# One single-core kernel of four fused layers: all steps of its hand-written plan in a new order

### What does this kernel compute?

```python
# x: (4, 256, 512) float32
x = x + attn_a(layernorm(x), Wqkv, bqkv, Wo, bo)   # one head of 128, softmax over 256 keys
x = x + ffn(layernorm(x))                          # x @ W.T + bias, W unpacked from int4: (w_int - zero) * scale
x = x + attn_b(layernorm(x), wq, wk, wv, wo)       # 32 heads of 16, rotary embedding, causal softmax
x = x + ffn(layernorm(x))                          # the same weights again
```

### Which lines change?

No step is added, removed or computed otherwise, and no function is edited: the only edit is the order of the list `PLAN`. The new list is one in which a planner keeps two-operand SBUF work of VectorE and of GpSimd from overlapping, and in which transfers queue behind one another. Within SyncE the order of the loads among themselves stays as it was; the loads of the fourth weight ("ww", 3) and of the rotary table now stand behind three of the four "QM" steps, of which ("QM", 3) waits for the last "QA". Within TensorE, VectorE, ScalarE and GpSimd the steps change places from the start to the end. The diff below is cut to the start, to the region around the first rotary step ("RO", 0), and to the end.

```diff
 PLAN = [
-    ("D", "wqkv", 1), ("QH", 1), ("QL", 1), ("D", "wqkv", 0), ("QH", 0), ("QL", 0), ("D", "xt", 0, 0), ("KP", 10),
-    ("XH", 0, 0), ("D", "xt", 1, 0), ("D", "wqkv", 2), ("XH", 1, 0), ("QH", 2), ("XL", 0, 0), ("QA", 0, 1, 0),
-    ("XL", 1, 0), ("QA", 0, 0, 0), ("QA", 1, 1, 0), ("QL", 2), ("D", "wqkv", 3), ("QH", 3), ("QL", 3), ("CS",),
-    ("D", "xt", 0, 1), ("XH", 0, 1), ("XL", 0, 1), ("D", "x", 0, 1), ("LN", 1, 0, 1), ("D", "x", 0, 0), ("LN", 1, 0, 0),
-    ("RS", 1, 0), ("QA", 0, 0, 1), ("D", "xt", 0, 2), ("QA", 0, 1, 1), ("XH", 0, 2), ("XL", 0, 2), ("D", "xt", 0, 3),
-    ("XH", 0, 3), ("QA", 0, 0, 2), ("D", "x", 1, 1), ("XL", 0, 3), ("QA", 0, 0, 3), ("D", "bqkv"), ("BC",),
...
-    ("D", "xt", 3, 0), ("XH", 3, 0), ("WT", 1), ("WC", 1), ("WD", 0, 1), ("D", "x", 3, 0), ("WT", 0), ("WL", 1, 0),
...
-    ("QA", 3, 0, 0), ("WL", 0, 1), ("OC", 1), ("WA", 1, 0), ("WA", 1, 1), ("LN", 3, 0, 0), ("EC", 2), ("XH", 3, 1),
-    ("XL", 3, 1), ("D", "ww", 3), ("WH", 1, 1), ("OA", 2), ("OC", 2), ("AI", 1), ("WD", 1, 0), ("D", "table"),
-    ("QA", 3, 1, 0), ("WH", 2, 1), ("RS", 3, 0), ("NO", 3, 0, 1), ("WD", 1, 1), ("LN", 2, 1, 1), ("WL", 1, 1),
-    ("QA", 3, 1, 1), ("QE", 3, 1), ("QA", 3, 0, 1), ("Z", 3, 0), ("QE", 3, 0), ("NO", 3, 0, 0), ("QM", 2), ("AI", 2),
-    ("T", 3, 0, 1), ("T", 3, 0, 0), ("QT", 3), ("WA", 2, 0), ("WA", 2, 1), ("TH", 3, 0, 1), ("TL", 3, 0, 1), ("QC", 3),
-    ("SA", 3), ("WL", 0, 0), ("TH", 3, 0, 0), ("LN", 2, 1, 0), ("RS", 2, 1), ("NO", 2, 1, 0), ("QM", 3),
-    ("TL", 3, 0, 0), ("PJ", 0, 0), ("PJ", 0, 1), ("QM", 0), ("PJ", 1, 0), ("AM", 3), ("AE", 3), ("ET", 3), ("WD", 2, 1),
-    ("LN", 2, 2, 1), ("RO", 0), ("BA", 1, 2, 0), ("NO", 2, 1, 1), ("T", 2, 1, 1), ("WL", 2, 1), ("WD", 2, 0),
-    ("LN", 2, 2, 0), ("T", 2, 1, 0), ("PJ", 1, 1), ("EC", 3), ("RO", 1), ("PJ", 2, 0), ("TH", 2, 1, 0), ("TL", 2, 1, 0),
...
-    ("DL", 3, 0, 1), ("WO", 3, 0, 0), ("TH", 4, 2, 1), ("WO", 3, 0, 1), ("DL", 3, 1, 0), ("DH", 3, 1, 1),
-    ("TL", 4, 2, 1), ("OD", 3, 0), ("LN", 4, 3, 0), ("NO", 4, 3, 0), ("DL", 3, 1, 1), ("WO", 3, 1, 0), ("WO", 3, 1, 1),
-    ("BA", 4, 2, 1), ("FS", 4, 2, 1), ("OD", 3, 1), ("RS", 4, 3, 0), ("BA", 4, 3, 0), ("T", 4, 3, 0), ("TH", 4, 3, 0),
-    ("F", 4, 2, 1), ("LN", 4, 3, 1), ("TL", 4, 3, 0), ("F", 4, 3, 0, 0), ("RW", 4, 3, 0), ("FS", 4, 3, 0),
-    ("RS", 4, 3, 1), ("FD", 4, 2, 1), ("NO", 4, 3, 1), ("RW", 4, 3, 1), ("FD", 4, 3, 0, 0), ("OS", 3, 0, 0),
-    ("OS", 1, 1), ("T", 4, 3, 1), ("OS", 2, 1), ("TH", 4, 3, 1), ("TL", 4, 3, 1), ("F", 4, 3, 0, 1), ("F", 4, 3, 1, 0),
-    ("F", 4, 3, 1, 1), ("BA", 4, 3, 1), ("FS", 4, 3, 1), ("FD", 4, 3, 0, 1), ("OS", 3, 0, 1), ("FD", 4, 3, 1, 0),
-    ("OS", 3, 1, 0), ("FD", 4, 3, 1, 1), ("OS", 3, 1, 1),
...
+    ("D", "wqkv", 1), ("D", "wqkv", 0), ("D", "xt", 0, 0), ("KP", 10), ("D", "xt", 1, 0), ("D", "wqkv", 2),
+    ("D", "wqkv", 3), ("QH", 1), ("D", "xt", 0, 1), ("QH", 0), ("QL", 1), ("D", "x", 0, 1), ("QL", 0),
+    ("D", "x", 0, 0), ("D", "xt", 0, 2), ("D", "xt", 0, 3), ("D", "x", 1, 1), ("D", "bqkv"), ("XH", 0, 0),
+    ("D", "x", 1, 0), ("XL", 0, 0), ("D", "wo1"), ("XH", 1, 0), ("QA", 0, 1, 0), ("D", "xt", 1, 1), ("QA", 0, 0, 0),
+    ("XL", 1, 0), ("D", "bias_o"), ("XH", 0, 1), ("D", "x", 2, 1), ("QA", 1, 1, 0), ("XL", 0, 1), ("D", "xt", 2, 1),
+    ("QH", 2), ("D", "x", 2, 0), ("QH", 3), ("D", "xt", 2, 0), ("QL", 2), ("XH", 0, 2), ("D", "q"), ("QL", 3),
+    ("QA", 0, 0, 1), ("D", "ww", 1), ("LN", 1, 0, 1), ("XH", 0, 3), ("D", "xt", 3, 0), ("CS",), ("LN", 1, 0, 0),
+    ("D", "x", 3, 0), ("D", "zs"), ("XL", 0, 2), ("RS", 1, 0), ("XL", 0, 3), ("QA", 0, 1, 1), ("LN", 1, 1, 0),
+    ("CE",), ("D", "x", 3, 1), ("QA", 0, 0, 2), ("XH", 1, 1), ("D", "ww", 2), ("QS",), ("LN", 1, 1, 1),
...
+    ("QA", 0, 0, 3), ("BC",), ("D", "bias_f"), ("Z", 0, 0), ("QA", 0, 1, 2), ("D", "ww", 0), ("Z", 0, 1),
+    ("RS", 1, 1), ("QE", 0, 0), ("QA", 0, 1, 3), ("D", "xt", 3, 1), ("BM",), ("QE", 0, 1), ("XL", 1, 1), ("QT", 0),
...
+    ("FD", 2, 0, 0), ("WH", 0, 1), ("F", 2, 0, 1), ("BA", 1, 1, 0), ("Z", 3, 1), ("AM", 2), ("OC", 1), ("WL", 0, 0),
+    ("LN", 3, 0, 0), ("AE", 2), ("WA", 1, 0), ("FD", 2, 0, 1), ("XH", 3, 1), ("WA", 1, 1), ("WH", 2, 1),
+    ("LN", 3, 0, 1), ("QA", 3, 0, 0), ("BA", 1, 2, 1), ("WH", 1, 1), ("AI", 1), ("WD", 1, 0), ("QA", 3, 1, 0),
+    ("RS", 3, 0), ("WH", 2, 0), ("XL", 3, 1), ("AI", 2), ("ET", 2), ("LN", 2, 1, 0), ("Z", 3, 0), ("QA", 3, 1, 1),
+    ("WL", 1, 1), ("NO", 3, 0, 1), ("WD", 1, 1), ("EC", 2), ("QA", 3, 0, 1), ("QE", 3, 1), ("NO", 3, 0, 0), ("OA", 2),
+    ("QE", 3, 0), ("QM", 3), ("WL", 0, 1), ("T", 3, 0, 1), ("LN", 2, 1, 1), ("OC", 2), ("T", 3, 0, 0), ("QM", 0),
+    ("QT", 3), ("TH", 3, 0, 0), ("WA", 2, 0), ("TH", 3, 0, 1), ("D", "ww", 3), ("QC", 3), ("RS", 2, 1),
+    ("D", "table"), ("TL", 3, 0, 1), ("WA", 2, 1), ("TL", 3, 0, 0), ("SA", 3), ("WD", 2, 0), ("WL", 2, 1),
+    ("NO", 2, 1, 0), ("PJ", 0, 0), ("AM", 3), ("AE", 3), ("PJ", 0, 1), ("NO", 2, 1, 1), ("BA", 2, 1, 0), ("ET", 3),
+    ("RO", 0), ("BA", 2, 1, 1), ("T", 2, 1, 1), ("T", 2, 1, 0), ("PJ", 1, 0), ("TH", 2, 1, 0), ("RP", 0),
+    ("TL", 2, 1, 0), ("LN", 2, 2, 0), ("PJ", 1, 1), ("PJ", 2, 0), ("WL", 2, 0), ("P1", 0), ("RO", 1), ("TH", 2, 1, 1),
+    ("WH", 3, 1), ("WD", 2, 1), ("PJ", 2, 1), ("EC", 3), ("TL", 2, 1, 1), ("R1", 0), ("LN", 2, 2, 1), ("F", 2, 1, 1),
...
+    ("NX", 14), ("EX", 15, 1), ("NB", 14), ("F", 4, 2, 0), ("FS", 4, 2, 1), ("FD", 4, 1, 1), ("TH", 4, 2, 1),
+    ("MK", 15, 1), ("DH", 3, 0, 0), ("DH", 3, 1, 0), ("PV", 15, 0), ("DL", 3, 0, 0), ("OS", 1, 1), ("PV", 15, 1),
+    ("DL", 3, 1, 0), ("OS", 0, 0), ("NA", 15), ("WO", 3, 0, 0), ("NX", 15), ("NB", 15), ("DH", 3, 0, 1),
+    ("DH", 3, 1, 1), ("DL", 3, 0, 1), ("DL", 3, 1, 1), ("WO", 3, 0, 1), ("TL", 4, 2, 1), ("WO", 3, 1, 0),
+    ("OD", 3, 0), ("LN", 4, 3, 0), ("FD", 4, 2, 0), ("NO", 4, 3, 0), ("RS", 4, 3, 0), ("WO", 3, 1, 1), ("T", 4, 3, 0),
+    ("OD", 3, 1), ("OS", 2, 0), ("F", 4, 2, 1), ("RW", 4, 3, 0), ("TH", 4, 3, 0), ("BA", 4, 3, 0), ("LN", 4, 3, 1),
+    ("TL", 4, 3, 0), ("NO", 4, 3, 1), ("RS", 4, 3, 1), ("FS", 4, 3, 0), ("T", 4, 3, 1), ("FD", 4, 2, 1),
+    ("F", 4, 3, 0, 0), ("TH", 4, 3, 1), ("RW", 4, 3, 1), ("BA", 4, 3, 1), ("F", 4, 3, 0, 1), ("TL", 4, 3, 1),
+    ("OS", 2, 1), ("FD", 4, 3, 0, 0), ("F", 4, 3, 1, 0), ("FD", 4, 3, 0, 1), ("OS", 3, 0, 0), ("F", 4, 3, 1, 1),
+    ("FS", 4, 3, 1), ("OS", 3, 0, 1), ("FD", 4, 3, 1, 0), ("FD", 4, 3, 1, 1), ("OS", 3, 1, 0), ("OS", 3, 1, 1),
...
 ]
```

### What did one profiled run look like?

How to read it: one execution, slowest core, us unless ns; L and a number is a source line. 1 busy time by engine, 2 the same in 40 slices (tenths; PEclk the granted TensorE clock), 3 DMA queues, 4 the chain that set the end, 5 groups by cost and what they waited for, 6 DMA issues and landing times.

```text
span 264.1 us, 6363 instructions
## 1 busy us (share of the span) xinstructions
PE 252.9 (96%) x2292; PEld 212.5 (80%) x2292; DVE 227.8 (86%) x416; ACT 142.5 (54%) x237; POOL 182.2 (69%) x226
## 2 busy tenths in 40 slices
PE   5899999999998999999999999999999999999993
PEld 1887888898988897987898799888778887777683
DVE  1769989767989999998889789999999899887896
ACT  3566898654355535547352558663336566266340
POOL 3156899999997847889759697467477664563371
PEclk9799999999999999999999999999999999999999
DMA  6999930502571855467028436653435625100204
GB/s 179 320 361 387 385 121 2 119 0 62 121 176 37 191 142 136 109 142 155 9 79 199 88 92 156 123 143 100 126 101 143 122 62 122 43 30 16 81 0 159
DMA packets 29110, 33.93 MB, mean 128 GB/s; under 512 B 4056, under 2 KB 20632, under 8 KB 29080
## 3 DMA queue, kind: packets, MB, share of 16 engines
q1 hardware_dynamic: 29080, 33.54, 47.5%
HBM read 25.00 MB, written 8.39 MB: 126 GB/s over the span
## 4 chain that ended last, share of the span: by engine, by line
PE 75%; DVE 8%; POOL 6%; issue 3%; DMA 3%; ACT 2%; SPq 1%; DVEq 0%; POOLq 0%; ACTq 0%
PE psum L961 13%; PE psum L963 11%; PE psum L962 11%; PE psum L1140 9%; PE psum L1125 5%; PE psum L1103 4%; PE psum L1055 4%; PE psum L1056 4%; PE psum L1127 3%; PE psum L985 2%; ACT E L773 2%; PE psum L1101 2%; PE psum L1045 2%; DMA XN<-x_transposed 2%; POOL X L603 2%
## 5 line engine op out<-in xcount | busy, mean ns | idle before, releaser
L630 POOL TENSOR_SCALAR_AFFINE_SELECT E<-E 128x512 f32<-128x512 f32 x64 | 40.4, 656 | 36.4 <-ACT E L773 36.2
L773 ACT ACTIVATE E<-psum 128x1536 f32<-128x1536 f32 x32 | 46.3, 1448 | 30.6 <-PE psum L1140 16.3
L910 DVE TENSOR_REDUCE nmax<-psum 128x4 f32<-128x512 f32 (+1 forms) x64 | 59.4, 945 | 1.9 <-PE psum L1103 1.8
L961 PE MATMUL psum<-XT_lo,wb_hi 128*128 128x256 f32 x128 | 37.5, 293 | 0.9 <-DVE XT_lo L836 0.9
L962 PE MATMUL psum<-XT_hi,wb_lo 128*128 128x256 f32 x128 | 36.1, 282 | 0.0
L963 PE MATMUL psum<-XT_hi,wb_hi 128*128 128x256 f32 x128 | 36.1, 282 | 0.0
L961 PE MATMUL psum<-wb_lo,XT_hi 128*128 128x256 f32 (+1 forms) x96 | 32.6, 340 | 0.1
L637 ACT ACTIVATE parts<-SH 128x512 bf16<-128x512 f32 x32 | 19.8, 626 | 21.8 <-POOL SH L623 12.6
L963 PE MATMUL psum<-wb_hi,XT_hi 128*128 128x256 f32 (+1 forms) x96 | 30.6, 319 | 0.0
L962 PE MATMUL psum<-wb_hi,XT_lo 128*128 128x256 f32 (+1 forms) x96 | 30.6, 319 | 0.0
L1103 PE MATMUL psum<-QK 128*128 128x128 bf16 x256 | 28.9, 220 | 0.2 <-DVE nmax L910 0.2
(11 more groups left out here) (119 smaller groups left out, 671.8 us busy)
## 6 DMA issues: line engine op xcount, KB each, us to landing
qk_parts<-parts SPq DMA_DIRECT2D x16, 384.0 KB, 2.8
QK<-qk_parts SPq DMA_DIRECT2D x32, 192.0 KB
QK<-qk_parts SPq DMA_DIRECT2D x32, 128.0 KB
X<-L_attn_a_x SPq DMA_DIRECT2D x8, 256.0 KB, 6.6
QK<-qk_parts SPq DMA_DIRECT2D x32, 64.0 KB
out<-X SPq DMA_DIRECT2D x6, 256.0 KB, 2.2
wb_raw<-L_attn_b_wk SPq DMA_DIRECT2D x1, 1024.0 KB, 10.6
wb_raw<-L_attn_b_wv SPq DMA_DIRECT2D x1, 1024.0 KB, 11.8
```

The lines of the kernel that those rows point to most:

```text
L630: last = nc.gpsimd.affine_select(out=e, in_=e, compare_op=ALU.is_ge, fill=0.0, base=0, pattern=[[0, GH], [1, P]], channel_multiplier=-1)
L773: nc.scalar.activation(E[:, n % 2], bank(3, 3), ACT.Exp, scale=float(HD) ** -0.5).then_inc(done[k], 1)
L910: nc.vector.tensor_reduce(nmax[:, u % 2, g::NG, t], (bank(1, 2) if t else bank(0)).rearrange("p (h k) -> p h k", h=GH), AX, ALU.max, negat ...
L961: nc.tensor.matmul(out_, stat[0], mov[1], start=first, stop=False)
```

### How long did it take before?

| | |
|---|---|
| device time, median of 3 (lowest to highest) | 265.22 us (263.98 to 265.91) |
| span of the profiled execution | 264.1 us |
| PE busy | 252.9 us, 96% |
| DVE busy | 227.8 us, 86% |
| POOL busy | 182.2 us, 69% |
| ACT busy | 142.5 us, 54% |
| chain that ended last, by engine | PE 75%, DVE 8%, POOL 6%, issue 3%, DMA 3%, ACT 2% |
| HBM read, written | 25.00 MB, 8.39 MB |

### What did the forecast say?

The prediction took TensorE to bound the kernel and summed 265.2 - 0.5 (end) - 1.5 (less hindrance and short waits) + 0.4 (late rotary table) = 263.6 us, in a range of 259.8 to 268.0 us.

### Faster or slower?

The kernel now needs 4.0% more time.

The new order takes 275.12 us (273.16 to 276.52, 4 runs) against 264.71 us for the kernel before in the same comparison: 10.4 us more, a ratio of 1.0396 with a 95% interval of 1.0356 to 1.0436. It is slower, where 263.6 us was forecast. The profiled execution has a span of 274.6 us against 264.1 us.

What follows compares the result with a forecast made beforehand.

Steps and rivals of the forecast that it cites:

- TensorE bounds the kernel, and the reordering can only work on its 11.2 us of idle time: Whole kernel: TensorE is busy 252.9 of 264.1 us and no matmul goes, so only its idle 11.2 us can change.
- a gain of 2.0 us: The two gains claimed: 0.5 us at the end and 1.5 us inside the kernel.
- VectorE and GpSimd hinder each other less, which gives 1.5 us back: Inside the kernel: less mutual hindrance removes most of a 0.9 us TensorE split wait and some hidden short waits, 1.5 us.
- The late rotary table costs 0.4 us: Near the first rotary step, 54.8 us: table issued behind mask rows and 1 MB of weights, charged 0.4 us.
- the worse case: Table lands some 3 us after the first rotary step could begin, TensorE runs dry after 60 us: 268.3 us.
- The start stays as it is: At the start: about 3.9 us of waits, identity 2.0 and first split input 1.9 us, stay unchanged.
- The waits for a transposed tile shrink, by 0.5 us at the end: Last 7 us: earlier last transpose and later last row-sum step shorten a 0.9 us wait by perhaps 0.5 us.

### Why was the prediction wrong?

The main cause of the outcome lies ahead of the first rotary step, in the stretch from 20 to 45 us. The new order puts bias adds and a weight split of GpSimd beside the three VectorE instructions that unpack the int4 weights, and these take 6.8 us instead of 2.6 us. TensorE waits 2.3 us for the unpacked weights, then 1.9 us for their last copy, and does 96 matmuls in the stretch instead of 136. With only the GpSimd steps moved away from the unpacking, to a later place, the kernel took 271.2 us instead of 275.1 us; with the adds moved mainly to an earlier place, 272.0 us. With two adds moved beside the unpacking in the kernel before, one of the three instructions and the split ahead of them became longer, and it took 265.8 us instead of 264.3 us. With the adds moved, the table early and the weight copies early, it took 270.1 us. The collision is thus the largest single part that the runs can name, 3 to 4 us of 10.4 us, and not the whole.

By the profiled executions of the two kernels, the first rotary step is 8.4 us late, the stretch from there to the first exponential of the second attention is as long as before (44.7 and 44.6 us), and the one from there to the end is 2.0 us longer.

Step by step:

- *TensorE bounds the kernel, and the reordering can only work on its 11.2 us of idle time.* The first half holds for the kernel before, where TensorE makes up 75% of the chain that ended last; in the new one it is 47%. The second half is the wrong frame. Idle time bounds what an order can gain; it does not bound what an order can lose. The forecast weighed a gain of 2.0 us against one risk of 0.4 us, for a change that moves nearly every step of a kernel in which VectorE was busy for 86% of the span. Idle time rose by 7.0 us, to 18.2 us.
- *VectorE and GpSimd hinder each other less, which gives 1.5 us back.* This is the step that failed, and it failed in sign. The new order was planned to keep two-operand work of the two engines apart. The unpacking reads one SBUF operand per instruction, so a rule on two-operand work does not cover it, and the adds went exactly there. The full edit has it, in a part that the printed diff leaves out: the adds ("BA", 1, 2, 0), ("BA", 1, 0, 1) and ("BA", 1, 1, 1) now surround the unpacking, ("DQ",). Nor were two-operand pairs kept apart in time: a split of VectorE just ahead of the unpacking took 1.57 us instead of 0.67 us beside the first add. The trace of before showed the unpacking beside a GpSimd without large work, at 0.69, 0.69 and 1.23 us. The Trainium skill ("SBUF — State Buffer", sections "SBUF: two separate sides" and "Who interferes with whom") states that the port pair shared by VectorE and GpSimd is an exclusive lock held for a whole instruction, and that `tensor_scalar` and `cast` can take it in their two-port modes, besides instructions with two SBUF inputs. This case agrees: `tensor_scalar` took 1.77 us instead of 0.69 us, and `cast` 3.27 us instead of 1.23 us.
- *Not in the prediction: the copies of the unpacked weight.* On ScalarE they now stand behind a softmax and two normalisations, which wait for VectorE and GpSimd. The first feed-forward matmul started 1.9 us after TensorE ran dry, as the last copy ended. With the GpSimd steps alone moved later it started at 36.0 us instead of 40.1 us, still behind a wait of 1.9 us; with the copies and the table early as well, that wait was gone, and it started at 35.6 us. What the copies cost by themselves no run shows.
- *The late rotary table costs 0.4 us.* The mechanism was right, and so was the lateness named for the worse case, 3 us: VectorE waited 3.3 us for it. But the sum charged 0.4 us without a row that gives this size. One of the mask loads ahead of the table waits for the last QA step (the projections of the first attention), so every delay ahead of it moves the table too; it was issued at 56.1 us and took 6.4 us to land. Its price in time is smaller than the wait. With the table early alone the kernel took 273.2 us instead of 275.1 us, and where the adds were moved too it made no difference (272.0 and 272.1 us).
- *The start stays as it is.* The wait for the identity stayed at 2.0 us. The one for the first split input, 1.9 us, vanished, and TensorE did 73 matmuls in the first 20 us instead of 67, but the runs do not show this as a gain of the order: the profiled execution of the kernel before was slow at its start, with a mean granted clock of 0.91 over these 20 us. A run with the same early order as that kernel (old steps up to the first rotary step, new order behind) waited 1.0 and 0.6 us there and had done 77 matmuls by 20 us, and the new order waited 0.4 to 1.0 us in the other runs and had done 65 to 75.
- *The waits for a transposed tile shrink, by 0.5 us at the end.* The two waits of 0.9 us became 0.2 us, but the end took as long: 21.3 us from the start of the last exponential of the second attention to the end before, 21.4 us after.
- *The clock* was in no term. The same matmuls are busy for 3.5 us longer. After the wait of 2.3 us for the unpacked weights the 384-column matmuls started 0.32 us apart, until 33.7 us, and then 0.17 us apart. After the wait of 1.9 us the 512-column matmuls of the feed-forward started 0.43 us apart, and from 45 us on again 0.23 us apart, as at the same place before: the lower and the upper of the two levels, 1.2 and 2.4 GHz. The timeline of TensorE in the new kernel:
```profile
31.12 0.52 PE L964 MATMUL psum<-wqkv_hi,XT_lo 128*128 128x384 f32 x1
31.44 0.52 PE L965 MATMUL psum<-wqkv_hi,XT_hi 128*128 128x384 f32 x1
...
40.08 0.47 PE L1057 MATMUL psum<-wf,XT_lo 128*128 128x512 f32 x1 [1.87 <-issue]
40.39 0.51 PE L1058 MATMUL psum<-wf,XT_hi 128*128 128x512 f32 x1
...
41.97 0.63 PE L1058 MATMUL psum<-wf,XT_hi 128*128 128x512 f32 x1
42.40 0.63 PE L1057 MATMUL psum<-wf,XT_lo 128*128 128x512 f32 x1
```
An idle stretch does not always have this price: with the table early alone, or with the adds moved earlier, the same wait of 1.87 us was followed by matmuls 0.23 us apart. Nor is the lower clock seen to make the front late: in a run with the same order up to the first rotary step and a clock of 1.00 from 20 to 45 us, the first feed-forward matmul started at the same 40.1 us and the first rotary step only 0.5 us earlier. Of the four timed executions of the new kernel the one with a mean clock of 1.000 took 273.16 us, still 8.5 us over before.

What stays open: some 6 us over before remain in the best of the edited orders (adds moved, table early, copies early). Its profiled span is 3.8 us over that of the kernel before, whose own start was slow. In it the first rotary step is 2.2 us late, for which no cause was isolated. The first exponential of the second attention starts at 101.1 us, 2.2 us later than before (98.8 us) and 6.3 us earlier than in the new order (107.3 us), and 166.8 us instead of 165.3 us pass from there to the end. In the new order it is 167.3 us. Two spliced plans agree: 166.7 us with the new order behind the first rotary step, 165.3 us with the old one. So the order behind that exponential costs 1.4 to 2.0 us, with waits of TensorE of at most 0.8 us each, for reloaded queries and keys and for split tiles. No run took these waits apart, and the early weight copies were tried only together with the other two edits. That the lock of the port pair is the mechanism rests on the durations and on the Trainium skill's rule; what the runs show is that the slow instructions come and go with GpSimd's large steps beside them, and that they end soon after those: the cast 1.1 us after the weight split ended, the second `tensor_scalar` 0.55 us after the last add.

### What carries over to other kernels?

Idle time of the bounding engine limits the gain of a new order and says nothing of the loss; for the loss, look for long instructions of other engines that feed it and ask what the new order puts beside them. When VectorE and GpSimd are to be kept apart, the one-operand copies, casts and `tensor_scalar` of VectorE on SBUF belong on the list as much as the two-operand work: here three of them lost 4.2 us to the GpSimd instructions beside them. Undoing one part by moving work elsewhere loads the place where it lands, so two such edits do not add up (3.9 us and 2.0 us alone, 2.6 us together); check where the moved work went before reading the time.

### What was not expected of the hardware?

The loss in a collision is lopsided. Beside VectorE's split and unpacking, the three bias adds of GpSimd took 4.64 us instead of 4.15 us for three in the kernel before (a single one took 1.28 us), and the weight split 2.68 us instead of 2.40 us, while VectorE's three instructions took 4.2 us more. The other direction exists for small work: GpSimd's power on 2 columns takes 0.71 us as a rule, 1.15 us where the unpacking began beside it in the kernel before, and 1.78 us beside the unpacking with the adds moved earlier and the table early.
